# Linear attention: score and weighted-sum products cut into blocks of 64, small blocks paired on halves of TensorE

## What was changed

In a chunk of 128 positions, the late 64 queries need all 128 keys, and the early 64 queries only the early 64 keys. The score product becomes one of 256 columns (four heads by 64 late queries) and two of 128 columns with 64 keys, of which the first writes partitions 0 to 63 and the second 64 to 127. The weighted sum becomes two of 128 columns with all values and two of 128 columns with 64 keys each, one from partitions 0 to 63, one from 64 to 127. For the second, ScalarE copies the early values a second time, to partitions 64 to 127 of a new buffer. The two halves of the output now lie in two banks, so that one step fills both and the next step waits until its copies are taken. The decay table and the mask get 384 columns for 512. The scratch of a later layer is allocated after layer 1, in its space.

```diff
@@ -246,6 +246,8 @@
 HALF = 512
 CHUNKS = HALF // P
 HALVES = S // HALF
+EARLY = P // 2
+SCORES = GROUP * EARLY + GROUP // 2 * EARLY
 SLOPES = [2.0 ** (-8.0 * (h + 1) / H) for h in range(H)]
 L1_UNITS = [(g, f) for g in range(HKV) for f in range(HALVES)]
 NU = len(L1_UNITS)
@@ -357,7 +359,7 @@
         wo = [[sb(f"wo_{part}{i}", [P, WO_PARTS, 512], F32R) for part in ("hi", "lo")] for i in range(2)]
         cos = sb("cos_sb", [P, S])
         sin = sb("sin_sb", [P, S])
-        decay = sb("decay_sb", [P, H, P])
+        decay = sb("decay_sb", [P, HKV, SCORES])
         outer = sb("outer_sb", [P, H, P])
         vdecay = sb("vdecay_sb", [P, H])
         stats = sb("stats", [P, T, 6])
@@ -372,6 +374,7 @@
         k_hi = sb("k_hi", [P, HALVES, HALF], F32R)
         k_lo = sb("k_lo", [P, HALVES, HALF], F32R)
         v_rows = sb("v_rows", [P, HALVES, 2, CHUNKS, DH])
+        v_again = sb("v_again", [P, HALVES, 2, CHUNKS, DH])
         swapped = sb("swapped", [P, NSWAP, HALF])
         scores = sb("scores", [P, 2, GROUP * P])
         q_dec = sb("q_dec", [P, 2, GROUP, P])
@@ -392,11 +395,12 @@
             return ctx.enter_context(nc.psum_tensor(name, [P, 512], F32))
 
         ps_s = [bank(f"ps_s{i}") for i in range(2)]
-        ps_o = [bank(f"ps_o{i}") for i in range(2)]
+        ps_o = ctx.enter_context(nc.psum_tensor("ps_o", [P, 2, 512], F32))
+        o_banks = [ps_o[:, i, :] for i in range(2)]
         proj = [bank(f"proj{i}") for i in range(NPROJ)]
         ps_u, ps_w = bank("ps_u"), bank("ps_w")
-        turn_banks = ps_s + ps_o
-        sum_banks = ps_s + ps_o[1:]
+        turn_banks = ps_s + o_banks
+        sum_banks = ps_s + o_banks[1:]
 
         def out_bank(s):
 
@@ -616,8 +620,7 @@
                 dve.wait_ge(scores_ready, s + 1)
                 if s >= 2:
                     dve.wait_ge(o_ready, s - 1)
-                nc.vector.tensor_tensor(scores[:, s % 2, :], ps_s[s % 2][:, :],
-                                        decay[:, g * GROUP:(g + 1) * GROUP, :].rearrange("p h i -> p (h i)"), ALU.mult).then_inc(masked, 1)
+                nc.vector.tensor_tensor(scores[:, s % 2, 0:SCORES], ps_s[s % 2][:, 0:SCORES], decay[:, g, :], ALU.mult).then_inc(masked, 1)
 
             def low_output(s):
                 if s in WHOLE:
@@ -625,8 +628,8 @@
                 dve.wait_ge(o_high, s + 1)
                 if s >= 2:
                     dve.wait_ge(projected, s - 1)
-                nc.vector.tensor_tensor(oT_lo[:, s % 2, :], ps_o[s % 2][:, :], oT_hi[:, s % 2, :].bitcast(F32), ALU.subtract)\
-                  .then_inc(o_taken, 1)
+                nc.vector.tensor_tensor(oT_lo[:, s % 2, :].rearrange("p (b c) -> p b c", b=2), ps_o[:, :, 0:2 * P],
+                                        oT_hi[:, s % 2, :].bitcast(F32).rearrange("p (b c) -> p b c", b=2), ALU.subtract).then_inc(o_taken, 1)
 
             def update_state(s):
                 g, _, _, c = chunk_of(s)
@@ -797,8 +800,9 @@
                 if kind == "C":
                     nc.scalar.activation(k_hi[:, f, :], src[:, :], ACT.Copy).then_inc(slot_act, 1)
                 else:
-                    nc.scalar.activation(v_rows[:, f, :, 2 * h:2 * h + 2, :], src[:, :].rearrange("p (c g e) -> p g c e", c=2, g=2), ACT.Copy)\
-                        .then_inc(slot_act, 1)
+                    of = src[:, :].rearrange("p (c g e) -> p g c e", c=2, g=2)
+                    nc.scalar.activation(v_rows[:, f, :, 2 * h:2 * h + 2, :], of, ACT.Copy)
+                    nc.scalar.activation(v_again[EARLY:P, f, :, 2 * h:2 * h + 2, :], of[0:EARLY], ACT.Copy).then_inc(slot_act, 1)
 
             def decay_values(s):
 
@@ -831,7 +835,8 @@
                 if s == WHOLE[0]:
 
                     act.wait_ge(sin_ready, NU * NROPED)
-                nc.scalar.activation((oT if s in WHOLE else oT_hi)[:, s % 2, :], ps_o[s % 2][:, :], ACT.Copy).then_inc(o_high, 1)
+                nc.scalar.activation((oT if s in WHOLE else oT_hi)[:, s % 2, :].rearrange("p (b c) -> p b c", b=2), ps_o[:, :, 0:2 * P], ACT.Copy)\
+                  .then_inc(o_high, 1)
 
             def take_weights(t):
                 if t == 0:
@@ -1037,29 +1042,41 @@
                 pe.wait_ge(roped, (s // CHUNKS + 1) * NROPED)
                 if s >= 2:
                     pe.wait_ge(masked, s - 1)
-                nc.tensor.matmul(ps_s[s % 2][:, :], kT[:, f, i * P:(i + 1) * P], qT[:, f, :, i * P:(i + 1) * P],
-                                 start=True, stop=True).then_inc(scores_ready, 1)
+                bank, at, late = ps_s[s % 2], i * P, i * P + EARLY
+                nc.tensor.matmul(bank[:, 0:GROUP * EARLY], kT[:, f, at:at + P], qT[:, f, :, late:late + EARLY], start=True, stop=True)
+                for n in range(2):
+                    last = nc.tensor.matmul(bank[n * EARLY:(n + 1) * EARLY, GROUP * EARLY:SCORES], kT[:, f, at:at + EARLY],
+                                            qT[:, f, 2 * n:2 * n + 2, at:at + EARLY], start=True, stop=True)
+                last.then_inc(scores_ready, 1)
 
             def weighted(s):
 
                 g, f, i, c = chunk_of(s)
-                if s >= 2:
-
-                    pe.wait_ge(o_taken, min(s - 1, WHOLE[0]))
-                    if s - 2 in WHOLE:
-                        pe.wait_ge(o_high, s - 1)
+                if s:
+
+                    pe.wait_ge(o_taken, min(s, WHOLE[0]))
+                    if s - 1 in WHOLE:
+                        pe.wait_ge(o_high, s)
                 if c:
                     pe.wait_ge(state_done, updates_before(s))
                     pe.wait_ge(q_dec_ready, carries_before(s) + 1)
                     for j in range(GROUP):
-                        nc.tensor.matmul(ps_o[s % 2][:, j * P:(j + 1) * P], state[:, j, :], q_dec[:, s % 2, j, :], start=j == 0, stop=False)
-                if s < 2:
-
-                    pe.wait_ge(turned_low, DK + s + 1)
+                        nc.tensor.matmul(ps_o[:, j // 2, j % 2 * P:(j % 2 + 1) * P], state[:, j, :], q_dec[:, s % 2, j, :],
+                                         start=j % 2 == 0, stop=False)
+                if s == 0:
+
+                    pe.wait_ge(turned_low, 2 * DK)
                 pe.wait_ge(masked, s + 1)
                 pe.wait_ge(slot_act, slots_until_values(s // CHUNKS))
-                nc.tensor.matmul(ps_o[s % 2][:, :], v_rows[:, f, g % 2, i, :], scores[:, s % 2, :], start=c == 0, stop=True)\
-                  .then_inc(o_ready, 1)
+                heads = [ps_o[:, n, 0:2 * P].rearrange("p (j i) -> p j i", i=P) for n in range(2)]
+                for n in range(2):
+                    nc.tensor.matmul(heads[n][:, :, EARLY:P], v_rows[:, f, g % 2, i, :], scores[:, s % 2, n * P:(n + 1) * P],
+                                     start=c == 0, stop=False)
+                for n, v in enumerate((v_rows, v_again)):
+                    rows = slice(n * EARLY, (n + 1) * EARLY)
+                    last = nc.tensor.matmul(heads[n][:, :, 0:EARLY], v[rows, f, g % 2, i, :], scores[rows, s % 2, GROUP * EARLY:SCORES],
+                                            start=False, stop=True)
+                last.then_inc(o_ready, 1)
 
             def update(s):
                 g, f, i, c = chunk_of(s)
```

More of the change, by code:

```diff
@@ L515, in _ @@
             load_values_weights(0)
-            sp.dma_start(decay[:, 0:GROUP, :], io["decay"][:, 0:GROUP, :]).then_inc(first_tables_in, 16)
+            sp.dma_start(decay[:, 0, :], io["decay"][:, 0, :]).then_inc(first_tables_in, 16)
             sp.dma_start(vdecay[:, :], io["vdecay"]).then_inc(first_tables_in, 16)
@@ L521, in _ @@
             load_values_weights(1)
-            for dst, name in ((decay, "decay"), (outer, "outer")):
-                sp.dma_start(dst[:, LATER, :], io[name][:, LATER, :]).then_inc(tables_in, 16)
+            sp.dma_start(decay[:, 1:HKV, :], io["decay"][:, 1:HKV, :]).then_inc(tables_in, 16)
+            sp.dma_start(outer[:, LATER, :], io["outer"][:, LATER, :]).then_inc(tables_in, 16)
             sp.dma_start(m.wr[:, :], io["w_r"].partition_broadcast(P)).then_inc(tables_in, 16)
@@ L1107, in keep_warm @@
                 for _ in range(n):
-                    nc.tensor.matmul(ps_o[0][:, :], xnT[0][:, 0, 0:P], xnT[0][:, 0, 0:512], start=True, stop=True)
+                    nc.tensor.matmul(o_banks[0], xnT[0][:, 0, 0:P], xnT[0][:, 0, 0:512], start=True, stop=True)
             def spread(t):
@@ L1124, in warm @@
                 for _ in range(n):
-                    nc.tensor.matmul(ps_o[0][:, 0:P], m.ones_b[:, :], m.ones_b[:, :], start=True, stop=True)
+                    nc.tensor.matmul(o_banks[0][:, 0:P], m.ones_b[:, :], m.ones_b[:, :], start=True, stop=True)
             def keep_warm_until_roped():
@@ L1193, in layer1_tables @@
     vdecay = np.exp(-slope[None, :] * (P - 1 - j)[:, None])
+    by_group = decay.reshape(P, HKV, GROUP, P)
+    late = by_group[..., EARLY:].reshape(P, HKV, -1)
+    early = np.concatenate([by_group[:EARLY, :, 0:2, :EARLY], by_group[:EARLY, :, 2:4, :EARLY]]).reshape(P, HKV, -1)
```

(4 more changed lines are left out.)

## The computation

```python
q = _rope(q); k = _rope(k)                       # (b, h, 1024, 128)
diag = jnp.where(diff >= 0, jnp.exp(-lam * diff), 0.0)
def step(kv, inp):
    qi, ki, vi = inp
    scores = jnp.einsum('bhid,bhjd->bhij', qi, ki) * diag[None]
    o_intra = jnp.einsum('bhij,bhje->bhie', scores, vi)
    o_inter = jnp.einsum('bhid,bhde->bhie', qi * q_dec, kv)
    kv = blk * kv + jnp.einsum('bhjd,bhje->bhde', ki * k_dec, vi)
    return (kv, o_intra + o_inter)
```

## Where the time went without the edit

| what | before |
|---|---|
| median of 3 runs | 380.88 us |
| the profiled execution's own time | 380.66 us |
| its span on the slowest core | 378.9 us |
| spans of the 8 cores | 377.7 to 378.9 us |
| PE (TensorE) busy | 366.7 us, 97% |
| DVE (VectorE) busy | 270.3 us, 71% |
| ACT (ScalarE) busy | 223.9 us, 59% |
| POOL (GpSimd) busy | 206.4 us, 54% |

### One profiled run, no edit

How to read it: one execution, slowest core, us unless ns; L and a number is a source line. 1 busy time by engine, 2 the same in 40 slices (tenths; PEclk the granted TensorE clock), 3 DMA queues, 4 the chain that set the end, 5 groups by cost and what they waited for, 6 DMA issues and landing times.

```text
span 378.9 us, 6574 instructions; the slowest of 8 cores (377.7 to 378.9 us)
## 1 busy us (share of the span) xinstructions
PE 366.7 (97%) x2209; PEld 283.3 (75%) x2209; DVE 270.3 (71%) x655; ACT 223.9 (59%) x493; POOL 206.4 (54%) x209
## 2 busy tenths in 40 slices
PE   8999999999999999999999999999999999989996
PEld 7876877768678778777777777687666777666786
DVE  3797788679668668767767988846747857882942
ACT  1798667467565565765666763732247696881532
POOL 2467567466666366467386775571247579730500
PEclk9999999999999999999999999999999999999999
DMA  6960102028020010000000000081000000000001
GB/s 180 345 192 2 55 2 70 2 59 218 8 69 2 0 57 0 2 2 0 2 0 3 0 2 3 4 269 34 0 2 1 0 3 0 2 0 0 3 2 56
DMA packets 9523, 15.60 MB, mean 41 GB/s; under 512 B 2705, under 2 KB 6418, under 8 KB 9362
## 3 DMA queue, kind: packets, MB, share of 16 engines
q1 hardware_dynamic: 8946, 14.92, 13.3%
q10 hardware_dynamic: 544, 0.26, 0.2%
HBM read 14.65 MB, written 0.52 MB: 40 GB/s over the span
## 4 chain that ended last, share of the span: by engine, by line
PE 80%; DVE 9%; ACT 5%; issue 3%; DMA 1%; POOL 1%; SPq 0%; DVEq 0%; POOLq 0%; ACTq 0%
PE proj L989 15%; PE ps_w L1100 11%; PE ps_o L1061 7%; PE ps_s L1040 7%; PE ps_o L1055 7%; PE ps_u L1074 5%; PE ps_y_c L2073 4%; PE ps_b_c L2080 2%; PE ps_b_c L2050 2%; PE ps_f_c L1988 2%; PE ps_f_c L2009 2%; DVE qT L586 1%; ACT probs_hi_c L1924 1%; DMA x_sb<-in_x 1%; ACT probs_c L1922 1%
## 5 line engine op out<-in xcount | busy, mean ns | idle before, releaser
L914 POOL TENSOR_TENSOR swapped<-swapped,sin_sb 128x512 f32<-128x512 f32 x40 | 53.2, 1334 | 37.3 <-ACT swapped L790 37.3
L938 POOL TENSOR_TENSOR v_dec_lo<-v_dec,v_dec_hi 128x512 fp32r<-128x512 f32 x28 | 36.3, 1296 | 37.4 <-ACT v_dec_hi L825 36.9
L989 PE MATMUL proj<-xnT_hi,wkq_hi 128*128 128x512 f32 x74 | 43.2, 583 | 0.1
L928 POOL TENSOR_TENSOR q_dec<-qT,outer_sb 128x512 f32<-128x512 f32 x28 | 41.0, 1464 | 4.1 <-DVE qT L586 2.5
L1881 POOL TENSOR_TENSOR probs_lo_c<-probs_c,probs_hi_c 128x512 fp32r<-128x512 f32 (+3 forms) x34 | 33.0, 994 | 9.5 <-ACT probs_hi_c L1924 9.2
L789 ACT ACTIVATE swapped<-proj 64x512 f32<-64x512 f32 x37 | 22.1, 597 | 25.7 <-PE proj L989 25.6
L814 ACT ACTIVATE v_dec<-v_rows,vdecay_sb 128x128 f32<-128x128 f32 x112 | 35.8, 392 | 0.3
L834 ACT ACTIVATE oT_hi<-ps_o 128x512 fp32r<-128x512 f32 x28 | 16.7, 596 | 31.9 <-PE ps_o L1061 31.9
L586 DVE TENSOR_TENSOR qT<-qT,swapped 128x512 f32<-128x512 f32 x32 | 32.6, 1038 | 1.5 <-POOL swapped L914 1.4
L1040 PE MATMUL ps_s<-qT,kT 128*128 128x512 f32 x64 | 33.3, 602 | 0.3 <-DVE qT L586 0.2
L628 DVE TENSOR_TENSOR oT_lo<-ps_o,oT_hi 128x512 fp32r<-128x512 f32 x28 | 19.3, 690 | 18.9 <-ACT oT_hi L834 18.9
(11 more groups left out here) (310 smaller groups left out, 974.7 us busy)
## 6 DMA issues: line engine op xcount, KB each, us to landing
raw_wo<-in_wo SPq DMA_DIRECT2D x4, 512.0 KB, 4.3
w<-in_w SPq DMA_DIRECT2D x2, 1024.0 KB
raw_kq<-in_wkq SPq DMA_DIRECT2D x3, 640.0 KB, 4.5
x_sb<-in_x SPq DMA_DIRECT2D x4, 256.0 KB, 5.3
rope_c<-in_a_rope SPq DMA_DIRECT2D x1, 1024.0 KB, 8.0
decay_sb<-in_decay SPq DMA_DIRECT2D x1, 768.0 KB, 10.2
outer_sb<-in_outer SPq DMA_DIRECT2D x1, 768.0 KB, 11.2
sel_in_c<-in_a_sel SPq DMA_DIRECT2D x1, 768.0 KB, 6.9
```

The costliest lines, as they stand in the source:

```text
L914: nc.gpsimd.tensor_tensor(swapped[:, r % NSWAP, :], swapped[:, r % NSWAP, :], sin[:, f * HALF:(f + 1) * HALF], ALU.mult)\
L928: nc.gpsimd.tensor_tensor(q_dec[:, s % 2, :, :], qT[:, f, :, i * P:(i + 1) * P], outer[:, g * GROUP:(g + 1) * GROUP, :], ALU.mult).then_in ...
L938: nc.gpsimd.tensor_tensor(v_dec_lo[:, n % 2, :], v_dec[:, n % 2, :], v_dec_hi[:, n % 2, :].bitcast(F32), ALU.subtract)\
L989: last = nc.tensor.matmul(dst, lhs(k, a), rhs(k, b), start=i == 0, stop=i == len(PRODUCTS) - 1)
```

## Timing with the edit

The edit cost 2.1% of the run time.

| what | before | after |
|---|---|---|
| median | 380.88 us | 388.66 us (388.08 to 389.11, 4 runs) |
| span of the profiled execution, slowest core | 378.9 us | 387.4 us |
| TensorE busy, matmul instructions | 366.7 us, 2209 | 374.8 us, 2529 |
| VectorE busy | 270.3 us | 266.9 us |
| ScalarE busy | 223.9 us | 229.1 us |

The ratio is 1.0206, with a 95% interval of 1.0187 to 1.0225: 7.8 us slower. TensorE streams fewer columns and yet is busy 8.1 us longer.

A forecast was written before the change was run, and what follows sets the result against it. TensorE was taken to bound the kernel where the change acts. The score's gain of 3.5 to 4.5 us, nothing from the weighted sum, less 1 us for VectorE's chain, gave 378.0 us, range 372.0 to 387.0 us.

The forecast's parts named there:

- TensorE bounds the stretch; the columns saved are worth 0.21 us a product, 13.8 us: Score and weighted-sum products: each falls from 0.86 to 0.65 us, saved twice in 32 steps, most given back at shape changes.
- The prediction took off 1 us for this: Steps with no projection to fill: less TensorE work hides VectorE's chain, so 1 us is taken off the gain.
- Halves by rows overlap: Small row-halved products: x8 using both halves took 1.07 us, x4 on one half 1.06 us, so the halves run together.
- Entering and leaving by rows costs 0.20 us, so the weighted sum breaks even: Weighted sum: 0.65 us of product plus 0.20 us for the shape change makes 0.85 us, nothing gained.
- By columns it costs 0.10 us, so the score gains 0.11 us: Score: 0.65 us plus 0.10 us allowed makes 0.75 us, gaining 0.11 to 0.14 us a step, 3.5 to 4.5 us.
- The single accumulator and the second copy of the values cost little: Output accumulator and ScalarE's extra copy: accumulator adds little, given VectorE's order; ScalarE is 59% busy and the copy off the chain.
- The other side: halves by columns do not overlap, 387 us: Score: without overlap it costs 1.06 us, 6.4 us more in 32 steps; slower by over 0.2% had chance 0.32.

## Afterwards

### Why the prediction was wrong

The prediction was 378.0 us, faster, within 372 to 387 us; the kernel takes 388.66 us. **The main cause: 64 times in layer 1 TensorE enters and leaves a halved shape, at about 0.40 us each time in the weighted sum and 0.35 us in the score, and the columns saved are worth only 0.21 us each.** With the same columns in whole products and no halves the kernel took 374.19 us, so the halved shapes make 14.5 us of difference.

- *TensorE bounds the stretch; the columns saved are worth 0.21 us a product, 13.8 us.* Right for the products: with the same 384 columns a product but no halves, a product took 0.18 to 0.20 us less. Too high as a sum: that kernel was 6.9 us faster than before and not 13.8, since VectorE and "issue" (time in which the profile shows nothing waited for) took 4.1 us more of the chain of waits. The prediction took off 1 us for this. So even a free change of shape would have brought only about 7 us.
- *Halves by rows overlap.* Right. Both halves started each pass within 0.01 us, and with both small blocks of the weighted sum on one half the kernel took 395.30 us, 6.6 us more than the change. The Trainium skill, page "TensorE: Matmul & The Clock Gate", section "Part 3: Packing small matmuls — row/col tiling", has products on different row groups running at once. The trace agrees: 140.67 and 140.68 us for the first passes of a pair.
- *Entering and leaving by rows costs 0.20 us, so the weighted sum breaks even.* This step failed. The 0.20 us were read from the start of a halved product to the start of the next whole one. That interval leaves out what lies ahead of the start, the gap on entering, and what lies behind the next start, that product's weights, which could not be loaded ahead. Around the weighted sum there are four pieces, by the starts of single matmuls: 0.09 us on entering, 0.10 us because the first pass takes 0.21 us for 0.11, 0.10 us on leaving, and 0.11 us because the first whole product takes 0.34 us for 0.23. That is 0.40 us; less the 0.21 us of columns, about 0.20 us lost a step. With the weighted sum alone halved the kernel took 385.57 us, 4.7 us more.
- *By columns it costs 0.10 us, so the score gains 0.11 us.* This failed too, in sign: the same four pieces are 0.09, 0.05, 0.10 and 0.11 us, 0.35 in all, so the score loses 0.14 us. With the score alone halved the kernel took 384.06 us, 3.2 us more. The 0.10 us was an allowance beside a row of 64 columns (0.46 us for 0.43 of streaming), and that interval holds hardly anything of a change of shape: its four matmuls are 64-column transposes between a 64-column product and whole ones, and the gap lies ahead of them.
- *The single accumulator and the second copy of the values cost little.* Right: with both in place and no halved block the kernel took 380.66 us, beside 380.86 before.
- *The other side: halves by columns do not overlap, 387 us.* The time came near, by another way. The four passes of the score's pair took 0.37 us from the first to the next product, 0.10 of them the exit; one after the other they alone would stream 0.43 us. They do overlap.

Rows of the kernel before had the missing pieces (the first stands ahead of those transposes, which start at 257.61; the next two ahead of halved products that start at 320.33; the last behind halved products, where the first whole one starts at 349.21):

```profile
257.30 0.38 PE L1423 MATMUL bank_a<-w,hT 128*64 128x256 f32 x1
319.90 0.33 PE L2073 MATMUL ps_y_c<-probs_hi_c,vals_c 128*128 128x384 f32 x1
320.07 0.33 PE L2073 MATMUL ps_y_c<-probs_lo_c,vals_c 128*128 128x384 f32 x1
349.54 0.62 PE L2080 MATMUL ps_b_c<-sel_c 128*128 128x512 f32 x2
```

The matmul at 257.30 takes 0.31 us to the transposes, where one of 256 columns takes 0.22. The one at 320.07 takes 0.26 us, its twin at 319.90 took 0.17. The whole one at 349.21 takes 0.33 us (to 349.54) for 0.23.

The sum of the product costs, 0.20 + 0.14 us in 32 steps, is 10.9 us, and 7.8 us were measured. The chain of waits of the changed kernel has the difference: "issue" and the rotation on VectorE fell from 3.1% of 206 us, 6.4 us, to 1.6% of 214 us, 3.4 us, in the shares that the lines show. Slower products partly fill waits that were there already. The single parts are not explained so well: 6.4 and 4.5 us of products gave 4.7 and 3.2 us of time, while all that is not TensorE's in the chain fell by 0.8 us with the score alone halved and not at all with the weighted sum alone. Part of the latter is that the 0.20 us hold ahead of a projection; in the 7 steps in which four transposes follow, the weighted sum loses 0.16 us. The rest stays open.

```profile
by line: PE proj L994 29.9%; PE ps_w L1117 19.7%; PE ps_o L1064 11.6%; PE ps_u L1091 9.3%; PE ps_s L1046 7.0%; PE ps_o L1073 6.4%; PE ps_o L1077 5.9%; PE ps_s L1048 5.2%; PE proj L1037 1.9%; issue 0.8%; DVE qT L590 0.5%; DVE qT L612 0.3%; P
```

This is the changed kernel's chain by line, 28 to 242 us; what waits "issue" stands for is not named in it. How the four pieces share between the draining and the loading of weights was not tried apart, but the trace tells something of it. Entering and leaving are 0.09 to 0.10 us by rows and by columns alike. The first pass inside goes with the weights: 0.10 us more by rows, where its weights have 128 columns and the next load starts 0.11 us behind the first, and 0.05 us more by columns, where they have 64 and the loads are 0.05 us apart.

### What to carry to other kernels

A small product on half of TensorE has to save more than about 0.35 us (by columns) to 0.40 us (by rows) of streaming each time the shape changes and changes back; two blocks of 128 fp32 columns save half of that. So gather many halved products behind one change of shape, which no run here tried, or leave them whole. And where TensorE is 97% busy, do not count every column saved: here, without halves, 6.9 us arrived of the 12.2 us by which the products had become shorter. And price a change of shape from the last whole product before it to the second whole product after it: the interval from one start to the next hides half of the cost or, where the change lies ahead of the first start, nearly all of it.

### What the runs showed of the hardware

- Around a pair of halved products the matmul before took 0.09 us longer and the last pass inside 0.10 us, by rows and by columns alike. The first pass inside took 0.10 us longer by rows and 0.05 us by columns, and the first matmul behind 0.11 us where it was a projection and 0.05 us where it was a 128-column transpose (150.38 to 150.54 us). Weights of 128 by 128 usually loaded 0.11 to 0.23 us ahead of their matmul, behind the one before; across a change of shape load and matmul started together (149.95 and 150.37 us).
- Two fp32 products on different halves interleaved their passes, though the kernel's code issues one product after the other: the first passes started 0.01 us apart at 140.67 and 140.68, the second ones both at 140.89.
- Within one half, with four passes in a row there, 64-row passes after the first followed each other at 0.11 us, as whole ones of 128 columns do.
